# Four graph layers on one core: paired node blocks, a ring of count blocks filled in the stage before, sums loaded back in two parts, and interleaved splits

**Profile.** The page is one execution under the profiler, slowest core; times in us unless marked ns, Lnnn a source line. Parts: engine busy times, 40 slices in busy tenths (PEclk is TensorE's granted clock), DMA queues, the critical chain, the costliest instruction groups (busy, mean ns, idle before and its releaser), DMA issues. The chain is left out here.

```text
span 5650.4 us, 104640 instructions
## 1 busy us (share of the span) xinstructions
PE 4329.2 (77%) x33209; PEld 3241.3 (57%) x33209; DVE 3867.2 (68%) x7868; ACT 1987.1 (35%) x4618; POOL 4065.8 (72%) x4249
## 2 busy tenths in 40 slices
PE   4677777777777766787788787877773899999499
PEld 4566766766666655666666666666652322222199
DVE  4224666666666425778778787877664699999777
ACT  1122333333333112222222222222121598999622
POOL 5777777777777775777777777777775377777555
PEclk8656666566666565555555555555555799999799
DMA  7965666666666544555555555555542344443397
GB/s 194 186 172 149 181 183 179 179 179 180 181 181 184 150 124 91 143 159 154 157 155 155 154 154 154 155 154 154 150 127 50 130 126 127 128 124 111 116 368 307
DMA packets 891153, 905.23 MB, mean 160 GB/s; under 512 B 629433, under 2 KB 773203, under 8 KB 874480
## 3 DMA queue, kind: packets, MB, share of 16 engines
q1 hardware_dynamic: 562512, 710.78, 40.0%
q0 software_dynamic: 115488, 115.45, 11.0%
q10 hardware_dynamic: 212608, 72.31, 5.6%
HBM read 659.37 MB, written 239.54 MB: 159 GB/s over the span
## 5 line engine op out<-in xcount | busy, mean ns | idle before, releaser
L515 POOL DMA_INDIRECT gatv_G<-gatv_src,src_cols x1612 | 1531.5, 950 | 533.9 <-issue 486.6
L515 POOL DMA_INDIRECT mlp_G<-mlp_src,src_cols x1612 | 1533.1, 951 | 526.7 <-issue 489.3
L561 DVE TENSOR_TENSOR mlp_zs<-mlp_z,mlp_G 128x448 f32<-128x448 f32 x231 | 144.1, 624 | 902.6 <-DMA mlp_G<-mlp_src,src_cols 867.7
L887 PE MATMUL mlp_z<-attr_w,mlp_attrT 128*128 128x256 f32 (+1 forms) x924 | 469.5, 608 | 373.2 <-DVE mlp_hot L534 281.1
L887 PE MATMUL gatv_z<-attr_w,gatv_attrT 112*128 112x448 f32 x462 | 422.4, 1018 | 433.5 <-DVE gatv_msg L605 425.3
L927 PE MATMUL gatv_sums<-gatv_msg,gatv_same 128*128 128x68 f32 x3234 | 645.4, 384 | 0.0
L927 PEld LDWEIGHTS gatv_sums<-gatv_msg,gatv_same 128*128 128x128 f32 x3234 | 643.2, 302 | 0.1
L2290 POOL TENSOR_TENSOR keys<-src_lo,gsoft_ring 128x512 f32<-128x512 f32 (+1 forms) x448 | 504.5, 1132 | 187.3 <-ACT src_lo L2432 178.4
L2355 PE MATMUL gsoft_acc<-keys,masks 128*64 128x512 f32 (+1 forms) x1568 | 557.6, 621 | 79.3 <-DVE keys L2528 44.0
L927 PE MATMUL mlp_sums<-mlp_zs,mlp_same 128*128 128x64 f32 x3234 | 605.0, 363 | 2.5 <-ACT mlp_out_rows L772 2.5
L927 PEld LDWEIGHTS mlp_sums<-mlp_zs,mlp_same 128*128 128x128 f32 x3234 | 576.0, 274 | 2.6 <-DVE mlp_same L547 2.6
(11 more groups left out here) (503 smaller groups left out, 8345.7 us busy)
## 6 DMA issues: line engine op xcount, KB each, us to landing
mean_block<-blocks SPq DMA_DIRECT2D x61, 1568.0 KB, 8.7
gsoft_ring<-blocks SPq DMA_DIRECT2D x105, 896.0 KB, 4.9
sums_gatv<-gatv_out_rows SPq DMA_DIRECT2D x231, 252.0 KB
mlp_rel<-rel_rows SPq DMA_DIRECT2D x116, 448.0 KB
gatv_rel<-rel_rows SPq DMA_DIRECT2D x116, 448.0 KB
sums_mlp<-mlp_out_rows SPq DMA_DIRECT2D x231, 224.0 KB
blocks<-masks SPq DMA_DIRECT2D x31, 1568.0 KB
blocks<-work SPq DMA_DIRECT2D x31, 1568.0 KB
```

The lines of the kernel that those rows point to most:

```text
L515: pool.indirect_dma_start(out=G[:, b.gq, j * L.gathered:(j + 1) * L.gathered], out_offset=None, in_=L.gather_table, in_offset=bass.Indirec ...
L561: nc.vector.tensor_tensor(total.rearrange("p (b w) -> p b w", w=w), made.rearrange("p (b w) -> p b w", w=w), Gv[:, b.gq, :, L.gathered - w ...
L887: pe.matmul(z[b.q % 2][:, t0 * w:(t0 + nt) * w], attrT[0:nt * ax, b.four, b.c % FOUR, g, :], S["attr_w"][ax][0:nt * ax, 0:nt * w], start=T ...
```

**Starting point.**

| what | value |
|---|---|
| time, median of 3 | 5653.43 us (5651.22 to 5660.64) |
| the profiled execution's own time | 5652.15 us |
| its span | 5650.4 us |
| busy share PE, DVE, ACT, POOL | 77%, 68%, 35%, 72% |
| granted TensorE clock, mean | 0.663 of full speed |
| DMA, mean over the span | 160 GB/s |
| ring loads of the third layer | 105 of 896.0 KB, median 4.9 us to landing |
| block loads of the last layer | 61 of 1568.0 KB, median 8.7 us to landing |

**Task.**

```python
def L0(x, e, src, dst):      # W1 is split by rows; the node parts are projected once per node
    m = relu(concat([x[src], x[dst], e], 1) @ W1 + b1) @ W2 + b2
    return segment_sum(m, dst)
def L1(x, src, dst, e):      # 4 heads of 16
    xl, xr = x @ W_l + b_l, x @ W_r + b_r
    logits = einsum("ehc,hc->eh", leaky_relu(xl[src] + xr[dst] + e @ W_e, 0.2), att)
    out = segment_sum(xl[src] * segment_softmax(logits, dst)[..., None], dst) + bias
    return gelu(batch_norm(out) * gamma + beta + x)
def L2(x, src, dst):         # one score per end of an edge
    h = x @ W
    att = segment_softmax(leaky_relu((h @ a1)[src] + (h @ a2)[dst], 0.2), dst)
    return elu(segment_sum(h[src] * att[:, None], dst))
def L3(x, src, dst):
    return segment_sum(x[src], dst) / maximum(count(dst), 1)[:, None]
for layer in (L0, L1, L2, L3):
    x = layernorm(x + layer(x))
```

**Patch.**

1. Two node blocks of 64 features are turned by one transpose of 128 columns and multiplied in one product with weights that stand twice on the diagonal of a matrix with zeros beside them. One projection job may cover eight blocks where the output has room.
2. The ring of the third layer is allocated before the second layer's node stage, whose SyncE queue fills its 12 slots once the batch sums are made. To make room, that stage keeps its sums and carried rows in `src_lo` and `keys`, and its shifted `x` in `masks` (written after the transposes that read there); `w1` and `bias0` share an area with the tile numbers.
3. The third layer fetches the scores of one span, not of two, ahead of its loop; span 0's columns are spread two units earlier; ScalarE runs one Exp early.
4. At the third layer's end the sums of chunks 0 to 4 are loaded back when the spans that they need are stored and their ring slots are free; chunks 5 and 6 follow the last stores. GpSimd divides chunks 0 and 1 ahead of the last span's stores.
5. In the last layer the eight steps of the splits run in an interleaved order on ScalarE and VectorE.

```diff
+def pairs(m):
+    assert m == 1 or m % 2 == 0
+    return [(j, min(2, m - j)) for j in range(0, m, 2)]
@@ Projection.on_tensor
-            for j in range(m):
-                last = pe.transpose(self.turned[n % 2][:, j * P:(j + 1) * P], source[:, k + j, :],
-                                    self.S["ident"][:, :])
+            for j, both in pairs(m):
+                last = pe.transpose(self.turned[n % 2][0:both * D, j // 2 * P:(j // 2 + 1) * P],
+                                    source[:, k + j:k + j + both, :].rearrange("p k f -> p (k f)"), self.S["ident"][:, :])
...
-            for j in range(m):
-                last = pe.matmul(self.out[n % 2][:, j * cols:(j + 1) * cols], self.lhsT[:, n % 2, j * P:(j + 1) * P],
-                                 weights, start=True, stop=True)
+            for j, both in pairs(m):
+                last = pe.matmul(self.out[n % 2][:, j * cols:(j + both) * cols],
+                                 self.lhsT[0:both * D, n % 2, j // 2 * P:(j // 2 + 1) * P],
+                                 weights[0:both * D, 0:both * cols], start=True, stop=True)
@@ Projection.on_scalar
-            act.activation(self.lhsT[:, n % 2, 0:m * P], self.turned[n % 2][:, 0:m * P], ACT.Copy
+            k, w = min(m, 2) * D, (m + 1) // 2 * P
+            act.activation(self.lhsT[0:k, n % 2, 0:w], self.turned[n % 2][0:k, 0:w], ACT.Copy
@@ table_jobs
-    return [(("table", c), k, min(SG, k0 + m0 - k), S["X"], L.weights, L.cols) for k in range(k0, k0 + m0, SG)]
+    at_once = min(CHUNK, 512 // L.cols)
+    return [(("table", c), k, min(at_once, k0 + m0 - k), S["X"], L.weights, L.cols) for k in range(k0, k0 + m0, at_once)]
@@ dense
+            node_sums, into_flat = (S[name][:, :].bitcast(F32)[:, 0:K * L.row] for name in ("src_lo", "keys"))
...
-                    jobs += [(("w2", c), k, min(SG, k0 + m0 - k), nodes, S["w2"][:, :], D)
-                             for k in range(k0, k0 + m0, SG)]
+                    jobs.append((("w2", c), k0, m0, nodes, S["w2"][:, :], D))
...
                 sp.wait_ge(tiles_loaded, 16 * 4)
+                sp.wait_ge(sum_made, 1)
+                for n in range(RING):
+                    load_blocks(sp, S, n, blocks_in)
+                sp.wait_ge(blocks_in, 16 * RING)
                 made.store_scores(sp)
...
+                dve.wait_ge(back, len(backs))
                 chain(v.tensor_tensor(shifted_x[:, :, :], X[:, 0:K, :], bc(S["beta"][:, :], 1, [P, K, D]), ALU.add))
+def load_blocks(sp, S, n, landed):
+    (h, q), c = SOFT_SPANS[n // CHUNKS_EACH], n % CHUNKS_EACH
+    blocks = S["blocks"].rearrange("p (s h e) -> p s h e", s=SB, e=P)
+    sp.dma_start(S["ring"][:, n % RING, 0:q, :, :], blocks[:, h:h + q, c * UNITS:(c + 1) * UNITS, :]).then_inc(landed, 16)
@@ soft_layer
-FIRST_ROWS = 2
+FIRST_ROWS = 1
+INTO_SLOT = 4
+WHOLE = SOFT_SPANS[-1][0] // SPAN_HALVES - 2
+EARLY_CHUNKS = 5
+LAST_IN_INTO = 102
+FIRST_DIVIDED = 2
...
             for n in range(SOFT_CHUNKS):
-                load(n)
+                if n >= RING:
+                    load(n)
...
+            on_pool, on_vector = units_before(UNITS * LAST_IN_INTO)
+            sp.wait_ge(heavy_made, on_pool)
+            sp.wait_ge(finished, on_vector)
             for q in range(2):
-                sp.wait_ge(rows_out[q], rows_stored(q, J))
+                sp.wait_ge(rows_out[q], rows_stored(q, WHOLE + 1))
             for c in range(NCH):
+                if c == EARLY_CHUNKS:
+                    for q in range(2):
+                        sp.wait_ge(rows_out[q], rows_stored(q, J))
                 sp.dma_start(into[:, span(c), :], node_view(S["merged"])[:, span(c), :]).then_inc(into_in[c], 16)
...
+            def divide(c):
+                s = span(c)
+                pool.wait_ge(per_node_made, c + 1)
+                nc.gpsimd.tensor_tensor(nodes[:, s, :], into[:, s, 0:D], spread(per_node[:, s], D), ALU.mult).then_inc(elu_in, 1)
...
+                        if j == J - 1 and c == 0:
+                            for first in range(FIRST_DIVIDED):
+                                divide(first)
                         store(j, c)
...
-                    pe.wait_ge(block_in[n % RING], 16 * (n // RING + 1))
+                    wait(pe, block_in[n % RING], 16 * (n // RING))
...
-                    if n % CE == 0 and u == 3 and 0 <= j < J:
+                    if n % CE == 0 and u == (3 if j else 1) and 0 <= j < J:
                         spread_columns(j)
...
             act.activation(norm[:, :], open_weight[0][:, 0:1], ACT.Sqrt).then_inc(rooted, 1)
+            act.activation(unread[:, :], S["ones"][:, 0:1], ACT.Exp)
@@ mean_layer
+SPLIT_ORDER = [(0, 0)] + [(i + 1 - part, part) for i in range(3) for part in range(2)] + [(3, 1)]
...
-            for i, (k, m) in enumerate(PARTS_OF):
-                act.activation(parts[:, k:k + m, 0:D], X[:, k:k + m, :], ACT.Copy).then_inc(rounded, 1)
-                act.wait_ge(lessened, 2 * i + 1)
-                act.activation(parts[:, k:k + m, W:W + D], left[:, k:k + m, :], ACT.Copy).then_inc(rounded, 1)
+            for i, part in SPLIT_ORDER:
+                round_part(i, part)
...
-            split(0)
-            split(1)
+            for i, part in SPLIT_ORDER:
+                split(i, part)
             chain(v.tensor_copy(lane[:, :], S["lanes"][:, 0:1]))
             v.tensor_copy(slot[:, :], S["iota"][:, :])
-            split(2)
...
-            split(3)
@@ build
+            "w2": sb("w2", [P, 2 * D]), "b2": sb("b2", [P, D]),
+            "wlr": sb("wlr", [P, 4 * D]), ...
+            "w3": sb("w3", [D, D + 2]), "a2": sb("a2", [D, 2]), "score_w": sb("score_w", [P, 4]),
...
+        with nc.sbuf_tensor("ring", [P, RING, SPAN_HALVES, UNITS, P], BF16) as ring:
+            S["ring"] = ring
+            dense(nc, layers[1], S, layers[2])
+            clear_semaphores(nc, numbers)
+            soft_layer(nc, layers[2], S, layers[3])
```

More of the change, by code:

```diff
@@ L1218, in _ @@
             pool.memset(S["attr_w"][32][:, :], 0.0)
+            pool.memset(S["w2"][:, :], 0.0)
+            pool.memset(S["wlr"][:, :], 0.0)
+            pool.memset(S["score_w"][:, :], 0.0)
             pool.memset(S["attr_w"][16][:, :], 0.0).then_inc(weights_cleared, 1)
@@ L1317, in _ @@
             dve.wait_ge(w3_turned, 1)
-            v.tensor_copy(w3T[:, :], scores_ps[0:D, 0:D]).then_inc(w3_copied, 1)
+            v.tensor_copy(w3T[:, :, :], bc(scores_ps[0:D, 0:D], 1, [D, 2, D])).then_inc(w3_copied, 1)
             dve.wait_ge(scores_made, 1)
             v.tensor_copy(S["w3"][:, D:D + 2], scores_ps[0:D, P:P + 2])
+            for half in range(2):
+                v.tensor_copy(S["score_w"][half * D:(half + 1) * D, 2 * half:2 * half + 2],
+                              scores_ps[half * D:(half + 1) * D, P:P + 2])
             dve.wait_ge(back_in, 80)
@@ L1367, in _ @@
             pe.wait_ge(w3_copied, 1)
-            pe.matmul(scores_ps[0:D, P:P + 2], w3T[:, :], S["a2"][:, :], start=True, stop=True
+            pe.matmul(scores_ps[:, P:P + 2], w3T[:, :, :].rearrange("p a f -> p (a f)"), S["a2"][:, :], start=True, stop=True
                       ).then_inc(scores_made, 1)
@@ L1447, in __init__ @@
         self.nc, self.S, self.jobs = nc, S, jobs
-        self.turned = [ctx.enter_context(nc.psum_tensor(f"{name}_turned{n}", [D, SG * P], F32)) for n in range(2)]
+        self.turned = [ctx.enter_context(nc.psum_tensor(f"{name}_turned{n}", [P, SG * P], F32)) for n in range(2)]
         self.out = [ctx.enter_context(nc.psum_tensor(f"{name}_out{n}", [P, 512], F32)) for n in range(2)]
-        self.lhsT = ctx.enter_context(nc.sbuf_tensor(name + "_lhsT", [D, 2, SG * P], F32))
+        self.lhsT = ctx.enter_context(nc.sbuf_tensor(name + "_lhsT", [P, 2, SG * P], F32))
         self.turned_made = ctx.enter_context(nc.semaphore(name + "_turned_made"))
@@ L1685, in sem @@
             return ctx.enter_context(nc.semaphore(f"{L.name}_d_{name}"))
-        node_sums = sb("node_sums", [P, K * L.row])
-        sums = node_sums[:, :].rearrange("p (k w) -> p k w", k=K)
-        into = sb("into", [P, K, L.row])
+        if L.name == "gatv2":
+            node_sums, into_flat = (S[name][:, :].bitcast(F32)[:, 0:K * L.row] for name in ("src_lo", "keys"))
+        else:
+            node_sums, into_flat = sb("node_sums", [P, K * L.row]), sb("into", [P, K * L.row])
+        sums, into = (t[:, :].rearrange("p (k w) -> p k w", k=K) for t in (node_sums, into_flat))
         (n_rest, k_rest), TR = TAIL_GROUPS[-1], NT - TA
@@ L2121, in units_before @@
     return n - vector, vector
+assert (WHOLE + 1) * SPAN_HALVES * P >= EARLY_CHUNKS * 1024 + ETILES - 1
+assert all(n < LAST_IN_INTO for n in range(SOFT_CHUNKS) if n % RING in (INTO_SLOT, INTO_SLOT + 1))
 assert CHUNKS_EACH * UNITS == HI == KN and CHUNKS_EACH + 2 <= LAG < RING - 1
+def load_blocks(sp, S, n, landed):
+    (h, q), c = SOFT_SPANS[n // CHUNKS_EACH], n % CHUNKS_EACH
+    blocks = S["blocks"].rearrange("p (s h e) -> p s h e", s=SB, e=P)
```

(35 more changed lines are left out.)

44 lines of the change are left out of this document (24 added, 20 removed).

**Estimate beforehand.** With the edge passes untouched, single chains of latency were taken to bound the seams between stages. Gains of 5, 8, 6, 9 and 5 us sum to 33, with 1 back: 5621 us, 5604 to 5641 holding it 8 times in 10.

**After the run.** Change in run time: -0.7%.

The changed kernel took 5615.0 us (median of 6 runs, 5611.58 to 5619.42), the kernel before 5654.41 us beside it (6 runs). The ratio is 0.993, with a 95% interval of 0.9918 to 0.9941: faster by 39 us.

The account below looks back on a forecast made before the run.

Parts of the forecast that it names:

- Third layer's start: Before span 0 is counted: seven ring slots filled during batch normalisation leave the path, fewer score fetches come ahead; 6 us gained.
- the smaller number of score fetches: Third layer's start: four score fetches instead of eight come ahead; counted within the 6 us, without its own size.
- End of the third layer: After the last accumulation, near 5296.7: five chunks loaded back early let the first start near 5299, not 5309; 9 us.
- Second node stage: Second layer: halved transposes and one score copy per chunk return about 1 us in five chunks, 3 at the tail; 8 us.
- Last layer: Splits: interleaved, scalar and vector copies overlap, so the last 14 products start near 5360, not 5364.87; 5 us.
- First node stage: First layer: pairs halve transposes and products, but arrivals hide that until the gathers end; only last chunks count, about 5 us.
- The strongest way to slower: 11 MB of ring loads at 160 GB/s take 69 us, slow the stage beside them: 5668 us; slower at all 0.03.
- One us back for clearing and waits: Whole kernel: extra clearing and waits cost 1 us, taken off the 33 us of summed gains.

**Why the prediction was nearly right, and one term half its size.**

The kernel became faster because work and transfers left the chains of latency between the stages; the edge passes, 72% of the span before, stayed as they were. The main cause is the ring of count blocks: filled during the second layer's node stage, it no longer holds up the third layer's first counts, and the layer's start shrank from 37.24 to 24.21 us. With those loads alone put back, that stretch took 35.99 us, so they make 11.8 us of the 40.5 us. The other seams give 9.1 (the sums), 8.7 (the last layer), 6.5 (second node stage) and some 1 to 3 us (first node stage).

The forecast was 5621 us, the measurement 5615.0. Its sum was 32 us; the medians differ by 39.4, the profiled spans by 40.5. That the two lie so near is in part luck: the third layer's start and the last layer gave 10.7 us more than forecast, the two node stages about 3 to 6 us less, and the edge passes, which the change doesn't touch, took 2.2 us more in this pair of traces. Term by term:

- **Third layer's start, forecast 6 us, measured 13.0.** This is the step that failed, by its size. The mechanism was right, seven slots that need not land any more, but the 6 us were given without a row. The timeline before had the price: TensorE waited 4.49, 0.32, 4.06 and 0.56 us for ring loads before the counts of span 0 were capped, 9.4 us in all, and the products behind the cap waited 0.72 us twice more, ahead of the transposed scores. From the start to the cap the time fell by 10.8 us (27.20 to 16.38), and from the cap to the copied grid by 2.2 (10.04 to 7.83). About 1.2 us of the 13.0 stay without a cause that a run shows: the kernel with all parts undone has 36.00 us here, not 37.24. The forecast named the smaller number of score fetches as a second gain; that held only behind the first: two spans instead of one (and the columns spread at their old place) cost 2.3 us with the ring full, and nothing with the ring late (36.00 and 35.99 us). So with two spans the early loads are worth 9.5 us (36.00 to 26.51), and with one 11.8.
- **End of the third layer, forecast 9 us, measured 9.1.** The chunks pass VectorE at 4.49 us each, before and after, and what was gained is the wait ahead of the first. With the early loads of the sums alone taken out, VectorE stood 8.52 us for them and the stretch gave back 8.6 us. That the size fits to a tenth is partly luck. The forecast took the row of 24 products, which ends at 5296.7, for the last accumulation, but three groups of four follow, the last to 5300.1; and it put the first chunk near 5309 by counting back, where the trace has 5311.31. Both are 2 to 3 us early, and the difference came out right.
- **Second node stage, forecast 8 us, measured 6.5.** The forecast counted 1 us for each of five chunks and 3 us at the tail. The chunks became 0.82 us shorter (5.35 to 4.53) and the tail 2.3 (9.89 to 7.60), which makes 6.4. The forecast read VectorE's wait for the square as the price, but TensorE set the pace: its transposes (1.91 us) and products (3.57 us) followed each other without a gap, 5.35 us a chunk. With pairs TensorE needs 1.11 and 1.87 us and waits twice in each chunk; VectorE, which stands for only 0.46 us of a chunk's 4.53 (twice for ScalarE), sets the pace, which is why halved work on TensorE returned only 0.82. The wait for the square didn't go to zero: 0.18 us of 0.73 stayed, and the rest of the 0.82 is one score copy a chunk (0.44 to 0.17 us). With single blocks alone put back, the end of this stage took 54.21 us, as before the change (54.18), and 47.84 with pairs.
- **Last layer, forecast 5 us, measured 8.7.** The overlap itself was right, and what the forecast left out is TensorE's clock. Before, the split products came in groups of 14 with waits between them, at half clock (1.2 GHz) throughout, and the 49 products that follow still took 6.02 us. After, 42 products run without a gap, the clock rises among them to full (2.4 GHz), and the next 49 take 4.39 us, which is 1.6 us. How much of the other 7.0 us is the clock's can be estimated: a group of 14 at half clock started 2.26 us ahead of what followed it (5364.87 to 5367.13), so 42 would take 6.8 us where they took 4.5. The overlap alone is then worth about 4.8 us, as forecast, and the clock about 3.9 of the 8.7. With the splits alone back in their old order, the splits took 16.09 us and the 49 products 6.18. In three of the five kernels with interleaved splits the clock rose later, and the splits took 10.2 to 10.4 us.
- **First node stage, forecast 5 us, measured 3.4 in this pair of traces.** Over all eight traces, kernels with pairs lie at 101.6 to 106.2 us and kernels without at 104.2 to 106.9. The forecast's own reason, that arrivals hide the faster projections until the last chunks, explains a small gain; its size is left open between 1 and 3 us. Behind the last fetches, where nothing hides it, pairs show 0.5 to 1.5 us; 1.0 of the 3.4 us is a shorter hand-over to the next layer (5.2 us where the kernel before stood 6.26), which kernels with single blocks and the rest of the new layout have too. Why it is shorter isn't shown.
- **The strongest way to slower: the ring loads run at the kernel's mean rate, take 69 us and hold the score store, 5668 us.** It did not happen. The mean of 160 GB/s is what the kernel asks for, not the most that its loads reach: they ran at 385 GB/s over 27 us, beside a batch normalisation that itself moves little (the whole stage had 27 GB/s before). The time from the last score copy to the end of the stage stayed (3.95 us before, 3.97 after), and the stage's end took 47.84 us with the loads in it and 47.84 us with them put back.
- **One us back for clearing and waits.** With all five parts undone and the clearing kept, the ratio to the kernel before is 0.9992 (0.9983 to 1.0002): no such cost is seen; by the interval it could be 1 us.

That the whole time moved by 0.7% while the means of the page hardly moved is in the nature of this kernel: the busy shares are averages over a span of which 4,100 us are edge passes. The single parts, 1 to 12 us each, also vanish in the interval of the whole time (0.33%, about 19 us), and only the lengths of their stretches tell them apart.

**What to carry to other kernels.**

Price a seam by adding up the waits that the timeline shows in it, each with its releaser, up to the row that the next stage hangs on, and not by an estimate; loads that stand there can move to an earlier stage whose own DMA share is low, if room is found for them. Two causes on one seam don't add: the second appears only once the first is gone, so undo each with the other in place. Where a part is smaller than the interval of the whole time, compare the length of its stretch over several traces, and let stretches that the part cannot touch show how much they vary. Before a wait is priced, look which engine of the stage has no gaps: in the second node stage that was TensorE, behind the wait of VectorE that the forecast had read.

**What the hardware showed beside it.**

- **The same products at two speeds.** The 42 products of the split stretch took 4.68 us in the profile of the changed kernel, at a granted clock of 0.79 on average, and 6.07 us in that of the kernel with its ring loads late, which has the same splits:

```profile
5327.08 6.07 PE L2863 MATMUL mean_y<-mean_parts,masks 128*128 128x195 bf16 x42 [0.61 <-DVE mean_parts L2931]
```

  There the clock averaged 0.59. So a change in one layer can seem to cost 1.4 us in another, by the moment at which the clock rises. The Trainium skill, "TensorE: Matmul & The Clock Gate", Part 1, says that the clock stands at half by default, that activity releases it, and that the moment differs from run to run. These runs agree, with 4.68 and 6.07 us for the same 42 instructions.
- **A busy TensorE at half clock.** In the first node stage, from 2150 to 2200 us, TensorE was busy for 49.6 to 49.7 of the 50 us in the three kernels with single blocks, at a granted clock of 0.50 throughout; with pairs it was busy for 28 to 32 us, and the clock averaged 0.68 to 0.74. These are transposes and products of fp32 data. So a TensorE without gaps is not always at full clock, as the split products (bf16) might suggest; why it stayed at half isn't shown.
- **Fetches beside loads.** The score fetches that GpSimd issues at the third layer's start took a median of 5.7 to 6.7 us to landing in the three kernels where SyncE's ring loads ran beside them, and 2.7 us in the five where those had landed earlier. The Trainium skill, "DMA: Bandwidth & Descriptors", section "Issuing engines are not separate DMA queues", says that transfers of different issuers share the same DMA engines and interleave; these medians agree, without showing which engines the transfers took.
- **A table load whose worth is not seen.** The early Exp took an ACT_TABLE_LOAD of 1.28 us out of the third layer's first weighing. The layer's middle took 843.64 us in the kernel before, and 841.62 to 843.27 in the seven with the early Exp: they differ among themselves by more than the load is long, so what it was worth can't be told.
